# Issuing the DMA turns of normalised tiles from ScalarE instead of SyncE in an attention and mixture-of-experts layer

**Profiler page.** The page is one execution under the profiler, slowest core; times in us unless marked ns, Lnnn a source line. Parts: engine busy times, 40 slices in busy tenths (PEclk is TensorE's granted clock), DMA queues, the critical chain, the costliest instruction groups (busy, mean ns, idle before and its releaser), DMA issues.

```text
span 1765.3 us, 23894 instructions; the slowest of 8 cores (1695.8 to 1765.3 us)
## 1 busy us (share of the span) xinstructions
PE 1345.7 (76%) x7724; PEld 662.9 (38%) x7724; DVE 784.3 (44%) x1386; ACT 543.0 (31%) x918; POOL 390.1 (22%) x438
## 2 busy tenths in 40 slices
PE   0657994999979867785529958999999999999000
PEld 0223442444434333342226423445555555554000
DVE  1334442555626444454325643234444344443567
ACT  2444441544526334445237321102222122212000
POOL 0000000101001000000001001024554455542774
PEclk9878996999989888987859968999999999999555
DMA  9898999998998999976388202158595947864898
GB/s 188 165 182 164 144 122 95 135 158 139 142 134 160 142 115 148 142 151 150 78 210 150 49 0 96 60 203 284 177 365 187 310 135 242 246 221 170 287 328 348
DMA packets 169832, 305.44 MB, mean 173 GB/s; under 512 B 110256, under 2 KB 110768, under 8 KB 164336
## 3 DMA queue, kind: packets, MB, share of 16 engines
q0 software_dynamic: 56720, 180.35, 46.4%
q1 hardware_dynamic: 112992, 123.58, 32.3%
HBM read 481.71 MB, written 110.62 MB: 336 GB/s over the span
## 4 chain that ended last, share of the span: by engine, by line
PE 36%; DMA 6%; issue 3%; DVE 2%; POOL 2%; ACT 1%; another core or an unknown queue 0%; DVEq 0%; SPq 0%; ACTq 0%; POOLq 0%
PE H L1240 15%; PE YP L1253 8%; PE H L1138 6%; DMA WBS<-ys_d,POSI 3%; PE YP L1151 3%; DMA xn_d<-WB 2%; PE XTP L1218 2%; POOL WBS L816 2%; PE ATP L1227 1%; ACT WB L1071 1%; DVE ACC L1024 0%; PE YP L1121 0%; PE LOP L1108 0%; DVE WB L947 0%; ACT WB L1072 0%
## 5 line engine op out<-in xcount | busy, mean ns | idle before, releaser
L561 PE MATMUL PS_PV<-VP,PTS 128*128 128x512 bf16 x1088 | 252.5, 385 | 0.0
L332 POOL DMA_DIRECT2D wb<-w_img x108 | 59.0, 547 | 726.3 <-PE PS_SE L540 316.2
L1012 DVE TENSOR_TENSOR SCR<-SIL,H 128x512 bf16<-128x512 f32 x79 | 54.3, 688 | 241.1 <-PE H L1240 122.3
L540 PE MATMUL PS_SO<-KP,Q 128*128 128x512 bf16 x664 | 154.0, 386 | 0.0
L561 PEld LDWEIGHTS PS_PV<-VP,PTS 128*128 128x128 bf16 x1088 | 105.3, 99 | 116.0 <-issue 7.8
L1240 PE MATMUL H<-WBS,SCR 128*128 128x512 bf16 x624 | 141.0, 379 | 0.1
L519 PE MATMUL PS_PV<-KP,VP 128*128 128x512 bf16 x256 | 69.4, 437 | 79.8 <-DMA KP<-VP 57.6
L1138 PE MATMUL H<-XF,WBS 128*128 128x512 bf16 x512 | 123.8, 402 | 1.9 <-DVE APRS L850 1.9
L389 DVE SCALAR_TENSOR_TENSOR ACC<-ACC,SM,PS_PV 128x1024 f32<-128x1024 f32 x56 | 71.6, 1279 | 81.8 <-PE PS_PV L561 81.4
L343 DVE BATCH_NORM_STATS2 SM<-STG 128x6 f32<-128x512 f32 x80 | 55.1, 689 | 115.3 <-DMA STG<-x_seq 69.3
L540 PE MATMUL PS_SE<-KP,Q 128*128 128x512 bf16 x424 | 105.6, 404 | 0.0
(11 more groups left out here) (174 smaller groups left out, 2016.2 us busy)
## 6 DMA issues: line engine op xcount, KB each, us to landing
wb<-w_img POOLq DMA_DIRECT2D x108, 512.0 KB, 11.6
STG<-x_seq SPq DMA_DIRECT2D x64, 512.0 KB, 9.5
ys_d<-APRS SPq DMA_DIRECT2D x40, 512.0 KB
ys_d<-XF SPq DMA_DIRECT2D x39, 512.0 KB
STG<-x_own SPq DMA_DIRECT2D x16, 512.0 KB, 5.8
XOWNF<-x_own POOLq DMA_DIRECT2D x16, 512.0 KB, 7.8
out<-ACC SPq DMA_DIRECT2D x16, 512.0 KB, 8.9
WBS<-wb SPq DMA_DIRECT2D x2, 2048.0 KB, 21.2
```

Of the source, the lines that this page charges most:

```text
L332: g.dma_start(dst, src).then_inc(cv_done, 16)
L540: ins = t.matmul(S[:, bank * 512:(bank + 1) * 512], qsl(dch, m * 128, 128), kslice(p % 2, dch, bank * 512, 512), start=(dch == 0 and bank ...
L561: ins = t.matmul(PS_PV[:, half * 512:(half + 1) * 512], PTS[:, lo: lo + 128], vslice(p % 2, kt, half * 512, 512), start=(kt == 0), stop=(k ...
```

**Old kernel.**

| what | value |
|---|---|
| time before, median of 3 runs (lowest to highest) | 1757.84 us (1748.49 to 1763.76) |
| the profiled execution's own time | 1766.89 us |
| its span on the slowest core | 1765.3 us |
| spans of the 8 cores | 1695.8 to 1765.3 us |
| TensorE matmuls busy in the span | 1345.7 us (76%) |
| ScalarE busy in the span | 543.0 us (31%) |
| the 80 turns, issue to landing, median | 8.8 us |
| share of the 16 DMA engines, 450 to 600 us | 1.01 |
| ScalarE busy in 450 to 600 us | 66.92 us |

**Task.**

```python
def _layernorm(x, axis=-1, eps=1e-5):
    m = jnp.mean(x, axis=axis, keepdims=True)
    v = jnp.var(x, axis=axis, keepdims=True)
    return (x - m) / jnp.sqrt(v + eps)
...
def _L0_attn_ref(input_data, qk, ov):
    ...
    scores = jnp.einsum('bsd,de,bte->bst', input_data, qk, input_data) / SCALE
    causal = jnp.tril(jnp.ones((S, S), dtype=bool))
    scores = jnp.where(causal, scores, -jnp.inf)
    attn = jax.nn.softmax(scores, axis=-1)
    return jnp.einsum('bst,btd,de->bse', attn, input_data, ov)
...
x = x + _L0_attn_ref(_layernorm(x, axis=-1), L0_attn_qk, L0_attn_ov)
x = x + _L0_ffn_ref(_layernorm(x, axis=-1), ...)
```

**Modification.** The turn of unit u is issued by ScalarE as the last step of that unit's norm. ScalarE first waits until its own write of the rows is complete and the columns are free. SyncE keeps the loads, each with a wait for the norm that frees its staging tile.

```diff
         def att_sync(s):
             w = Once(s)
 
-            def transpose(u):
-                w.wait_ge(u_norm, u + 1)
-                cols_free(w, u)
-                s.dma_start_transpose(unit_cols(u), unit_row(u)).then_inc(xt_in[u % 8], 16)
-
-            for u in range(NUNIT + 3):
-                if u >= 3:
-                    transpose(u - 3)
-                if u < NUNIT:
-                    src = x_own[u] if u < NSLOT else x_seq[(u - NSLOT) * 128:(u - NSLOT + 1) * 128, :]
-                    s.dma_start(stg(u), src).then_inc(x_ld[u % 3], 16)
+            for u in range(NUNIT):
+                src = x_own[u] if u < NSLOT else x_seq[(u - NSLOT) * 128:(u - NSLOT + 1) * 128, :]
+                w.wait_ge(u_norm, u - 2)
+                s.dma_start(stg(u), src).then_inc(x_ld[u % 3], 16)
...
                 s.activation(unit_row(u), stg(u), AF.Identity, scale=lncell(lane, RSTD),
                              bias=lncell(lane, NMR)).then_inc(u_norm, 1)
+                w.wait_ge(u_norm, u + 1)
+                cols_free(w, u)
+                s.dma_start_transpose(unit_cols(u), unit_row(u)).then_inc(xt_in[u % 8], 16)
```

**Predicted.** The prediction took TensorE's back-to-back matmuls to set the pace of the attention half, until about 835 us. It summed +25 us for the hold and 8 us back to about +17 us: 1,775 us, range 1,720 to 1,825 us.

**Effect.** Run time went up by 5.6%.

The change makes the kernel slower: the ratio to the kernel before is 1.056, with a 95% interval of 1.044 to 1.068. The two runs behind it took 1851.41 and 1852.23 us, against a median of 1757.84 us before. Runs in which one die showed a lower clock than the other, here two more at 1908.15 and 1913.18 us, are left out of every ratio, on both sides, so that it differs a little from 1852/1758.

A forecast was written before the change was run, and what follows sets the result against it.

The forecast's parts named there:

- ScalarE is held in front of the softmax, and TensorE waits for it: Attention half: turn issues moved to ScalarE delay softmax exponentials; one 5.56 us issue would make TensorE's exponential some 2 us late.
- Size of the hold, +25 us: Attention half: net cost counted for long turn issues on ScalarE, after panel-start waits take up part of about 101 us.
- 3.7 us of slack: Softmax: time between an exponential's end at about 327.5 and TensorE wanting it at 331.26; shorter issues counted as free.
- 101 us of excess over the slack: Turns issued after 160 us: 18 held their engine longer than 3.7 us, their excess adding up to about 101 us.
- The panel-start waits absorb up to 76 us of the hold: Panel starts: TensorE already waits 76.4 us in six waits for turned key tiles, so delays there can fall into them.
- Loads freed from standing behind a turn give 8 us back: x_seq loads no longer queue behind turn issues: 8 us of VectorE's 69.3 us counted back, as transfers still compete.
- The other side, two queues that bring the issues down to 1.2 us: Rival: separate queues shorten issues, panel-start waits shrink by half or more, about 1,715 us; chance of faster 0.30.

**Why the prediction was wrong.**

The change took 5.6% more time, some 94 us, and the runs show two causes. Holding ScalarE for each turn's issue, with queues and order as before, cost 2.1% (1.021 of the time before, 1.010 to 1.031), some 37 us. (What moved along with the issue, ScalarE's wait for free columns, held it noticeably at one unit of the 80 only, for 3.0 to 4.5 us.) The other part, at least as large, comes from loads that are now on another queue than the turns and get in front of a turn still in flight: with the change kept but the loads put behind the turns on ScalarE's one queue the kernel took 1.027 of the time before, and with two queues but each load held back until the turn of its staging tile had landed it took 1.024, against 1.056 for the change. So the second cause is worth about 3% of 1,758 us, or 51 to 56 us. Neither run is quite clean: the first adds the loads' issue to ScalarE's time (65 us a core), the second starts the loads later. They agree all the same.

The two do not simply add up. With the turns alone on SyncE's queue, the loads on ScalarE's and ScalarE hardly held, the kernel took 1.078 of the time before, more than with both causes at work. The hold may slow the pace of the units and so spare the turns; no run shows that.

The prediction was 1,775 us, in a range of 1,720 to 1,825 us; the measured times are 1851 and 1852 us. Point by point:

- **ScalarE is held in front of the softmax, and TensorE waits for it: right.** TensorE's waits for ScalarE rose from 52.7 to 140.5 us a core; in one place the issue of a turn held ScalarE for 19.07 us and TensorE stood still for 27.02 us.
- **Size of the hold, +25 us: too small.** Alone it cost 2.1%, some 37 us of 1,758. Two things made it too small. The prediction took 3.7 us of slack, read at one exponential, for the slack everywhere; a fixed hold of 1.4 us after each norm was indeed free (1.001, 0.995 to 1.007), but one of 2.55 us, below that slack, cost 2.8%. And it counted only turns after 160 us, while the last matmul of the projection of the queries, whose evictions are also ScalarE's, started at 158 us with the hold alone and at 171 us after the change, against 149 us before (medians of the cores). On the other side, its 101 us of excess over the slack, put down to 18 turns (19 in the trace, with the same sum), was that of the slowest core, which had the most: over the eight cores the mean is 58 us.
- **The panel-start waits absorb up to 76 us of the hold: much less.** With the hold alone, waits for ScalarE rose by 69 us a core, and those for turned tiles fell by 29 us (123.0 to 94.3). After the change they fell by only 11 us. That the sum of the hold came out near its size, 25 against 37 us, is in part luck: too much excess was set off against too much absorption.
- **Loads freed from standing behind a turn give 8 us back, since the transfers share the same DMA engines: this step failed, in its sign.** VectorE's wait for loads of x_seq did fall, from 69.3 to 17.6 us on the slowest core. But in its place the turns in flight beside a load came later, and the kernel lost 51 to 56 us. In one queue a load issued behind a turn in flight never landed before it (none of 616 turns was overtaken in the kernel before); after the change 109 of 402 were. With the turns alone on SyncE's queue and only the short load issues on ScalarE, 441 of 514 were, the turns took a median of 13.7 us to land instead of 7.8, and the kernel took 1.078 of the time before. Gating the load on the end of the turn's issue changed nothing (1.055), gating it on the landing did (1.024): it is the transfer in flight that matters.
- **The other side, two queues that bring the issues down to 1.2 us: wrong.** The longest issue on the slowest core was 22.2 us after and 24.9 us before, and the issues added up to 236 and 238 us a core. With one queue on ScalarE they added up to 162 us, and with two queues and the load held back until the landing to 163 us; single issues still took up to 18.6 and 19.7 us there, and what makes those long no run shows.

How the DMA engines choose between two queues no trace here shows. The Trainium skill, page "DMA: Bandwidth & Descriptors", section "SWDGE vs HWDGE vs iDMA", says that each DMA engine serves several internal queues in turn; by that rule a load on a second queue takes turns with the packets of the turn instead of following them. The runs agree in so far as loads overtook turns on two queues and never on one, and as removing the second queue, or much of the overlap, took the ratio from 1.056 to 1.027 and 1.024. In all these kernels GpSimd's conversions used the DMA engines at the same time; whether a second queue costs as much without them is open.

The same page of the Trainium skill, in "Issuing engines are not separate DMA queues", says that issuing from several engines saves only the sequencer's time for the issue, usually small beside the transfer. Here there was little to save, since SyncE had only the loads to issue besides; and beside a landing of 8 us the issue was not small, 236/80 = 3.0 us on average and up to 22.8 us.

**What to carry to other kernels.**

Before a DMA's issue is moved to a compute engine, add up how long the issues hold the engine that issues them now, the longest ones too, and look at what stands behind them in the new engine's order. When two streams of transfers shared a queue, ask what that order protected: here the load stayed behind the turn, and splitting them cost about 3% on top of the 2% of the held engine. A slack read at one place is not the slack of the loop; a fixed delay put into the kernel measures it in one run.

**What the runs showed of the hardware.**

- The issue of a transpose of 128 x 1,024 bf16 elements held its engine for 1.22 to 34.3 us over these runs; the shortest was 1.216 us on SyncE and 1.232 us on ScalarE. How long depended on what else was issued: 162 us for the 80 of a core when loads came behind them in the queue on ScalarE, 446 us when the loads went out on a second queue and ScalarE was hardly held.
- On one queue no load landed before a turn issued ahead of it, in 616 cases with SyncE's queue and 616 with ScalarE's. With the same order on two queues 188 of 616 turns were overtaken, and their mean time from issue to landing was 11.5 us instead of 7.8.
- A wait that vanishes need not shorten anything: VectorE's waits for loads fell by 52 us on the slowest cores while the attention grew by 93.5 us a core.
